# Attention loop written out, TensorE's turn order changed, maxima signalled per head, first expert's weights split inside the attention stage

## The diff under test

The loop becomes 64 written-out steps, and its conditions are decided when the program is built. TensorE's step begins with the transposes of the probabilities; scores of the next two steps come at the end of odd steps, values in even steps, and several lags shift. The maximum of each head signals by itself, and so do the first four transposes of a step (`ptransA_done`). K and Q transposes alternate. The layernorm of x2 goes from GpSimd to VectorE, and the two halves of Q are made with a tensor-tensor multiply. The first expert's split goes to GpSimd inside the loop, in 12 pieces of a copy and a subtraction each.

```diff
         def turns(eng, step, depth):
-            with eng.Fori(0, NIT) as i:
+            for i in range(NIT):
                 for s in range(SPT):
                     step(i, s)
...
         # POOL
-                    ins = pool.tensor_scalar(qT[u][:, par, :, P * q:P * q + P], q_raw[q][:, :, :],
-                                             half_of[:, par:par + 1], None, ALU.mult)
+                    ins = pool.tensor_tensor(qT[u][:, par, :, P * q:P * q + P], q_raw[q][:, :, :],
+                                             half_of[:, par:par + 1].unsqueeze(2).broadcast_to([P, NC, P]), ALU.mult)
...
+            def split_first(i, m):
+                if m < 2:
+                    part = wts[:, 0, m, :]
+                    hi = part[:, 0:MAT // 2][:, bass.ds(i * 512, 512)]
+                    lo = part[:, MAT // 2:MAT][:, bass.ds(i * 512, 512)]
+                    src = raw[m][:, bass.ds(i * 512, 512)]
...
+                pool.wait_ge(L[f"raw{m}"], landed(1))
+                pool.tensor_copy(hi, src).then_inc(S["first_split"], 1)
+                pool.wait_ge(S["first_split"], times(i * 6 + 2 * m + 1))
+                pool.nop().then_inc(S["pool_waited"], 1)
+                pool.tensor_tensor(lo, src, hi.bitcast(F32), ALU.subtract).then_inc(S["first_split"], 1)
...
+                if i is not None and s in (3, 7, 11):
+                    split_first(i, s // 4)
             turns(pool, step, DEPTH)
...
-            for m in range(3):
-                w_lo(0, 0, m)
...
         # ACT
             def exps(i, s):
-                act.wait_ge(S["max_done"], times(n + 1))
-                act.wait_ge(S["ptrans_done"], times(n - 1))
+                act.wait_ge(S["ptransB_done"], times(n - 1))
...
                 for a in range(4):
                     h = head_place(s, a)
+                    act.wait_ge(S["max_done"], times(4 * n + a + 1))
...
             def copy_ptA(i, s):
-                act.wait_ge(S["ptrans_done"], times(n + 1))
+                act.wait_ge(S["ptransA_done"], times(n + 1))
...
-            for m in range(3):
-                w_hi(0, 0, m)
...
         # DVE
                 for a in range(4):
-                    ins = dve.tensor_tensor_reduce(
+                    dve.tensor_tensor_reduce(
...
-                        accum_out=neg_max[g][:, a:a + 1])
-                ins.then_inc(S["max_done"], 1)
+                        accum_out=neg_max[g][:, a:a + 1]).then_inc(S["max_done"], 1)
...
-                for lag, task in ((3, copy_rsum_T), (11, copy_logits), (8, copy_xn_T), (5, norm_y), (6, residual),
-                                  (2, invert_sums), (6, stats2)):
+                for lag, task in ((3, copy_rsum_T), (11, copy_logits), (10, copy_xn_T), (4, norm_y), (5, residual),
+                                  (2, invert_sums), (5, stats2), (6, norm_x2)):
...
         # PE
             def step(i, s):
-                if i is not None and s % 2 == 0:
-                    scores(i, s)
-                if s % 4 == 0:
-                    TAIL[0](i, s)
-                if s % 2 == 1:
-                    next_item(pe, i, s, lambda b, k, u: rounds_copied(b, k // 2 + 1))
-                    lag_task(pe, i, s, 4, values)
-                lag_task(pe, i, s, 2, prob_transposes)
-                if s % 4 != 0:
-                    if s == 1:
-                        pe.wait_ge(S["w_T_copied"], times(1))
-                    TAIL[s % 4](i, s)
+                lag_task(i, s, 2, prob_transposes)
+                if s == 1:
+                    pe.wait_ge(S["w_T_copied"], times(1))
+                TAIL[s % 4](i, s)
                 if s % 2 == 0:
+                    lag_task(i, s, 3, values)
+                else:
+                    if i is not None and i * SPT + s + 1 < NIT * SPT:
+                        scores((i * SPT + s + 1) // SPT, (s + 1) % SPT)
                     def round_task(b, k, u):
...
```

More of the change, by code:

```diff
@@ L201, in attention_and_experts @@
         ps_xT = ps[:, 7, :]
-        PE_SEMS = ["scores_done", "ptrans_done", "pv_done", "round_done", "rsum_T_done", "rbc_done",
+        PE_SEMS = ["scores_done", "ptransA_done", "ptransB_done", "pv_done", "round_done", "rsum_T_done", "rbc_done",
                    "proj_done", "xn_T_ps_done", "logits_done", "w_T_ps_done",
@@ L215, in attention_and_experts @@
                     "silu_done", "xT_hi_done", "hT_hi_done", "y_small_done", "w_hi_done"]
-        POOL_SEMS = ["q_ln_done", "q_split", "v_bd_done", "xn_done",
+        POOL_SEMS = ["q_ln_done", "q_split", "v_bd_done",
                      "rstd1_done", "rstd2_done", "consts_done", "res_done", "pool_link", "w_lo_done", "w3_lo_done",
-                     "gate_link", "gates_done", "slot_vals_done",
+                     "gate_link", "gates_done", "slot_vals_done", "first_split",
                      "rows_read", "adds_landed", "pool_waited"]
@@ L242, in within @@
                                       "the If around it leaves the loop's register in this range")
[L244 to L250, removed]
         def last_of_tile(s, lag):
@@ L263, in turns, with lag_task @@
                 step(None, s)
[L265 to L271, removed]
+        def lag_task(i, s, lag, task):
+            at = (NIT * SPT if i is None else i * SPT) + s - lag - (SPT if i is None else 0)
+            if 0 <= at < NIT * SPT:
+                task(at // SPT, at % SPT)
         DEPTH = 11
@@ L284, in head_place, with next_item @@
             return c * 8 + (2 * (g // 2) + par) * 2 + g % 2
[L286 to L295, removed]
+        def next_item(i, s, task):
+            if i is not None and i * 2 + s // 8 + 1 < B:
+                b = i * 2 + s // 8 + 1
+                task(b, s % 8, b % 2)
         block = stack.enter_context(nc.Block())
@@ L305, in load_k @@
             def load_k(b, m):
-                sp.wait_ge(S["round_done"], times((b - 1) * 4 + m + 1))
+                sp.wait_ge(S["round_done"], times((b - 1) * 4 + 2 * m + 1))
                 sp.dma_start(k_in[m][:, :], ctx_t[b * 2 + m, :, :]).then_inc(L[f"k_in{m}"], 16)
@@ L355, in step, with load_after @@
             def step(i, s):
-                if i is not None:
[L357 to L366, removed]
+                def load_after(b, k, u):
+                    if b + 1 < B:
+                        if k in (2, 6):
+                            load_k(b + 1, k // 4)
+                        else:
+                            load_x(b + 1, k // 4)
+                        if k == 7:
+                            load_v(b + 1)
+                if s % 4 in (2, 3):
+                    next_item(i, s, load_after)
+                if i is not None:
                     if s % 4 == 3:
@@ L370, in step @@
                         sp.dma_start(x_res[q][:, :], x_t[t, :, :]).then_inc(L[f"x_res{q}"], 16)
+                if last_of_tile(s, 5):
+                    lag_task(i, s, 5, store_x2)
                 if last_of_tile(s, 6):
-                    lag_task(sp, i, s, 6, store_x2)
-                if last_of_tile(s, 7):
-                    lag_task(sp, i, s, 7, store_xn)
+                    lag_task(i, s, 6, store_xn)
             turns(sp, step, DEPTH)
@@ L448, in normalise @@
                 pool.wait_ge(S["rstd1_done"], times(b * 2 + q + 1))
-                pool.wait_ge(S["round_done"], times((b - 1) * 4 + 3 + q))
+                pool.wait_ge(S["round_done"], times((b - 1) * 4 + 2 * q + 2))
                 pool.nop().then_inc(S["pool_waited"], 1)
@@ L477, in rstd2_task @@
                 pool.tensor_tensor(rstd2[:, :], ve2[:, :], neg_half[:, :], ALU.pow).then_inc(S["rstd2_done"], 1)
[L479 to L486, removed]
             def add_bias(i, s):
@@ L492, in add_bias @@
                 pool.tensor_tensor(x_res[q][:, :], x_res[q][:, :], bias_all[:, :], ALU.add).then_inc(S["res_done"], 1)
+            def split_first(i, m):
[4 more added lines that the diff above has]
+                    src = raw[m][:, bass.ds(i * 512, 512)]
+                else:
+                    both = wts[:, 0, m, :].rearrange("p (c a n) -> p c a n", c=NF, a=2)
+                    hi, lo = both[:, bass.ds(i * 2, 2), 0, :], both[:, bass.ds(i * 2, 2), 1, :]
+                    src = raw[m][:, :].rearrange("p (c n) -> p c n", c=NF)[:, bass.ds(i * 2, 2), :]
+                pool.wait_ge(L[f"raw{m}"], landed(1))
[3 more added lines that the diff above has]
+                pool.tensor_tensor(lo, src, hi.bitcast(F32), ALU.subtract).then_inc(S["first_split"], 1)
             pool.wait_ge(S["halves_done"], times(2))
@@ L498, in step @@
             def step(i, s):
[L499 to L507, removed]
+                if last_of_tile(s, 5):
+                    lag_task(i, s, 5, rstd2_task)
+                if s % 8 in (2, 6):
+                    next_item(i, s, lambda b, k, u: (rstd1_task(b, k // 4), normalise(b, k // 4)))
+                if s % 8 == 4:
+                    next_item(i, s, lambda b, k, u: split_q(b, 0, u))
```

(121 more changed lines are left out.)

3 lines of the change are left out of this document (1 added, 2 removed).

## The computation

```python
def _L0_xattn_ref(q, k, v, W_proj, b_proj):      # k = v = ctx, WINDOW = 64
    scores = jnp.einsum('bhqd,bhkd->bhqk', qh, kh) * scale
    scores = jnp.where(dist[None, None] > WINDOW, -jnp.inf, scores)
    attn = jax.nn.softmax(scores, axis=-1)
    y = jnp.einsum('bhqk,bhkd->bhqd', attn, vh)
...
    return y @ W_proj.T + b_proj
def _L0_ffn_ref(x, Wg, W1, W3, W2):              # E = 8, F = 1024
    logits = xf @ Wg
    top_v, top_i = jax.lax.top_k(logits, TOP_K)
    top_w = jax.nn.softmax(top_v, axis=-1)
    h1 = jnp.einsum('nd,edf->enf', xf, W1)
    h3 = jnp.einsum('nd,edf->enf', xf, W3)
    y = jnp.einsum('enf,efd->end', jax.nn.silu(h1) * h3, W2)
...
x = x + _L0_xattn_ref(_layernorm(x), ctx, ctx, W_proj, b_proj)
x = x + _L0_ffn_ref(_layernorm(x), Wg, W1, W3, W2)
```

## The kernel as it stood

| what | value |
|---|---|
| time, median of 3 | 673.23 us (673.07 to 673.47) |
| the profiled execution: its time, its span | 670.42 us, 668.7 us |
| busy share: PE, DVE, ACT, POOL | 81%, 52%, 51%, 50% |
| loop and drain of the attention stage | about 18 to 238.6 us |
| 166 to 216 us: PE, DVE, ACT, POOL busy | 39.61, 35.64, 38.84, 26.84 us |
| exponentials (L630), 256 times | 112.9 us, mean 444 ns |
| masked maxima (L783), 256 times | 76.2 us, mean 352 ns |
| 66 to 216 us: ScalarE before a copy of transposes (L640), for PE | 24.6 us, 31 waits |
| the same, before exponentials (L630), for DVE's maxima | 14.5 us, 14 waits |
| split remainder on POOL (L524) in 225 to 300 us, 5 times | 24.6 us, mean 4931 ns |
| routing: last logits copied, first expert matmuls | 241.1 us, 278.4 us |

### Profiler output for the unedited kernel

One profiled execution on the slowest core, in us unless ns is written; L12 is line 12 of the kernel. 1 busy time (PEld: TensorE's weight loads), 2 busy tenths in 40 slices (PEclk: granted clock), 3 DMA queues, 4 the chain that ended last, 5 costly groups with the idle time before them and its releaser, 6 DMA issues.

```text
span 668.7 us, 17452 instructions
## 1 busy us (share of the span) xinstructions
PE 541.6 (81%) x3930; PEld 447.6 (67%) x3931; DVE 346.6 (52%) x1133; ACT 340.9 (51%) x884; POOL 334.1 (50%) x326
## 2 busy tenths in 40 slices
PE   3776877677779710889999999989999979999980
PEld 2555665565557510778888888867888858888870
DVE  4775766576677469443443543363353363333351
ACT  2886776677678700253465463453454533334340
POOL 5545365464554283273376676373475472333322
PEclk9999988889999855789999999997999979999995
DMA  7632121213210105043152645225162011111112
GB/s 225 172 88 72 41 79 55 72 41 85 66 38 32 40 16 191 27 143 97 24 179 57 212 100 152 35 75 157 24 207 45 16 31 25 32 25 25 30 16 24
DMA packets 39108, 51.34 MB, mean 77 GB/s; under 512 B 5568, under 2 KB 33728, under 8 KB 39072
## 3 DMA queue, kind: packets, MB, share of 16 engines
q1 hardware_dynamic: 31584, 40.59, 19.2%
q0 software_dynamic: 7488, 10.39, 9.1%
HBM read 41.32 MB, written 9.64 MB: 76 GB/s over the span
## 4 chain that ended last, share of the span: by engine, by line
PE 68%; issue 13%; DVE 11%; DMA 2%; ACT 2%; DVEq 1%; POOL 1%; SPq 1%; POOLq 0%; ACTq 0%
PE ps L1248 31%; PE ps L1262 10%; PE ps L1264 5%; PE ps L1306 5%; PE ps L1083 5%; PE ps L1070 3%; DVE masked L783 2%; PE ps L1099 2%; PE ps L1121 2%; PE ps L1225 1%; DMA out_dram<-y_out,add_row 1%; ACT probs L630 1%; PE ps L1215 1%; DVE row_hot L951 1%; DVE cand L900 1%
## 5 line engine op out<-in xcount | busy, mean ns | idle before, releaser
L1248 PE MATMUL ps<-wts,xT 128*128 x896 | 220.7, 403 | 4.8 <-issue 2.8
L1248 PEld LDWEIGHTS ps<-wts,xT 128*128 128x128 f32 x896 | 170.2, 193 | 40.4 <-issue 5.7
L630 ACT ACTIVATE probs<-masked,neg_max 128x192 f32<-128x192 f32 x256 | 112.9, 444 | 17.4 <-DVE neg_max L783 16.9
L1262 PE MATMUL ps<-wts,hT 128*128 x298 | 109.2, 406 | 4.4 <-DVE hT L1035 4.4
L1020 DVE TENSOR_TENSOR hidden<-ps,gated 128x512 f32<-128x512 f32 x78 | 53.1, 690 | 112.1 <-PE ps L1248 76.3
L524 POOL TENSOR_TENSOR wts<-raw,wts 128x2048 f32 (+1 forms) x17 | 86.5, 5094 | 23.6 <-ACT wts L673 15.7
L783 DVE CUSTOM_DVE_ANT_0 masked<-ps,mask 128x192 f32<-128x192 f32 x256 | 76.2, 352 | 24.2 <-issue 12.2
L1264 PE MATMUL ps<-wts,hT 128*128 x298 | 83.7, 281 | 0.0
L575 POOL DMA_INDIRECT out_dram<-y_out,add_row x39 | 62.5, 1602 | 36.4 <-POOL add_row L572 36.4
L717 ACT ACTIVATE gated<-ps 128x512 f32<-128x512 f32 x78 | 45.9, 597 | 57.1 <-PE ps L1248 56.1
L1083 PE MATMUL ps<-ident,probs 128*128 128x128 f32 x384 | 60.1, 296 | 9.2 <-DVE probs_T L793 7.9
(11 more groups left out here) (151 smaller groups left out, 830.9 us busy)
## 6 DMA issues: line engine op xcount, KB each, us to landing
raw<-in_L_ffn_W_dram SPq DMA_DIRECT2D x24, 1024.0 KB, 5.0
v_in<-in_ctx_dram SPq DMA_DIRECT2D x16, 256.0 KB, 4.0
x_in<-in_x_dram SPq DMA_DIRECT2D x16, 128.0 KB, 2.1
k_in<-in_ctx_dram SPq DMA_DIRECT2D x16, 128.0 KB, 2.7
x_res<-in_x_dram SPq DMA_DIRECT2D x16, 128.0 KB, 2.4
out_dram<-x SPq DMA_DIRECT2D x16, 128.0 KB, 1.7
xn_rows_dram<-xn SPq DMA_DIRECT2D x16, 128.0 KB, 1.8
xg<-xn_rows_dram,gather_row POOLq DMA_INDIRECT x39, 2.9
```

Of the source, the lines that this page charges most:

```text
L630: ins = act.activation(probs[g][:, a // 2, :, a % 2, :], masked[g][:, a, :].rearrange("p (j c) -> p j c", j=3), ACT.Exp, scale=-1.0, bias= ...
L1248: ins = pe.matmul(ps_h[:, m, a, :], xT[n][:, x_part, c, :], w[:, part, c, HALF * a:HALF * a + HALF], start=first or not whole, stop=last)
L1262: pe.matmul(ps_out[:, :], hT[n][:, 0, c, :], w[:, c, :, :].rearrange("p a n -> p (a n)"), start=(c == cs[0]), stop=False)
```

## On the chip

Run time went down by 7.9%.

The kernel after takes 619.21 us (median of 4, 618.22 to 620.40) against 673.15 (4 executions of before): ratio 0.921, 95% interval 0.9176 to 0.9244. The forecast was 638 with 618 to 660. The profiled execution has a span of 616.5 us.

A forecast was written before the change was run, and what follows sets the result against it. The prediction took a ring of handovers between engines, none of them full, to bound the attention stage. Its sum was 673 - 16 (round ends) - 13 (earlier maxima and copy) - 8 (routing) + 2 (interference) = 638 us, range 618 to 660.

The forecast's parts named there:

- the term of 13 us for the earlier maxima: Attention stage: exponentials start after the first of four maxima and ScalarE's copy after four of six transposes; 13 us saved.
- 16 us: Attention loop: instruction issue of 2.55 and 2.88 us around the branch goes at three round ends; 16 us saved.
- 8 us were forecast: Routing, first top-2 pass: two VectorE operations drop to 0.30 us once GpSimd's weight split leaves; 8 us saved.
- 2 us were set aside for GpSimd's interference: Attention loop: GpSimd's split pieces may interfere with VectorE there, in shorter pieces; 2 us added.
- the strongest way to a slower time (682 us): Attention loop: GpSimd's 30 us of pieces stall VectorE throughout, written-out code fetched no better; 682 us, chance of slower 0.07.
- an estimate of 0.3: Layernorm moved to VectorE: 16 times about 0.3 us, estimated from its other 256-column operations.
- The expert loop stays: Expert loop: unchanged, as the change acts on the attention stage and the routing behind it.

## Looking back

### Why the prediction was right, and where its sum was not

The forecast was 638 us with 618 to 660; the change measured 619.2 against 673.2. Direction and range held; the gain was 54 us and not 35. That the time lies in the range is in part luck: it is 1.2 us above the lower end, the term of 13 us for the earlier maxima brought nothing where it was tried, and two gains had no term: 16 us inside the loop's rounds and 14 us that came with the rest of the change.

**The main cause** is the attention stage, 41.7 us shorter in the trace (241.1 to 199.4), and in it the loop written out: that edit alone, put into the kernel before, shortened the stage by 27.5 us, to 213.6. The other 14 us come with the rest of the change (the new order of the queues, the shorter lags, the work moved between engines), and a further 9.7 us with the routing. The expert loop varies by itself, with the order of GpSimd and VectorE at each change of expert (below). With VectorE made to go first there, the totals are 654.7 us for before, 628.7 with the loop written out, 604.8 for the whole change.

**The written-out loop: right edit, but less at the round ends and as much again inside the rounds.** The prediction counted 16 us, two gaps of 2.55 and 2.88 us of instruction issue at each of three round ends. The first exponentials of steps 15, 31 and 47 lay 5.9, 7.6 and 5.7 us ahead of the next step's, against 2.6 with the loop written out: 11.4 us at the ends, not 16. The other 16 of the 27.5 us were inside the rounds, for which the prediction had no term. Steps 16 to 31 took 58.0 us in the loop and 46.9 written out, and only 5.0 of those 11.2 us were at their end. One chain at one boundary could not show this; the pace of the steps, loop against written out, does.

More than half of the inner part goes, by estimate, with TensorE's clock. In the loop of the kernel before, the granted clock was 0.50, which is 1.2 GHz, in seven stretches of 3.4 us between 66 and 203 us; with the loop written out there was one. The first of these windows lies at a round's end, where TensorE was busy 0.57 of 4.00 us; the second is the stretch that follows, kernel before (stretch, its length, then busy us of TensorE, its weight loads, VectorE, ScalarE and GpSimd with their instructions, granted clock, DMA share, GB/s):

```profile
120.40:124.40 4.00, 0.57 (x15) 0.33 (x7) 1.24 (x6) 0.61 (x3) 0.17 (x1) 1.00 0.65 159
124.50:127.80 3.30, 3.30 (x17) 2.47 (x19) 1.84 (x11) 3.30 (x15) 0.00 (x0) 0.50 0.00 0
```

What one such stretch costs shows in two groups of eight steps (steps 16 to 23 and 24 to 31) of the kernel with the loop written out and VectorE made to go first at each change of expert. The group with a stretch takes 24.9 us, the one without 23.4, with the same 246 matmuls:

```profile
59.70:84.60 24.90, 19.89 (x246) 15.97 (x246) 18.63 (x100) 20.30 (x77) 15.17 (x17) 0.93 0.26 75
84.60:108.00 23.40, 18.39 (x246) 14.72 (x246) 18.63 (x99) 20.28 (x77) 15.16 (x17) 1.00 0.28 81
```

By estimate from these rows, six stretches fewer at 1.5 us each are 9 of the 16 us. Steps 16 to 31 of the kernel before bear that out: the six steps in which its three stretches lie hold 4.4 of the 6.2 us that were inside that round. Ahead of the five stretches that do not follow a round's end TensorE was busy 1.9 to 2.3 of 4.0 us, and that the loop makes the clock fall there is not shown. What makes up the remaining 7 us, the conditions or the register arithmetic, was not tried. The Trainium skill ("Advanced Engine Details and Errata", Control Flow Timing) gives about 51 ns for a branch and 108 ns for a compare with a branch; the 2.55 and 2.88 us of issue around this loop's branch are far above what such a figure alone would lead one to count.

**The per-head maxima: a term that brought nothing where it was tried.** The prediction booked 13 us for exponentials that start after the first of four maxima and for ScalarE's earlier copy. With the maxima signalled all together again, the kernel after took 619.5 us and not 627 to 640, and its steps were as long as with four signals. ScalarE's wait for maxima rose from 1.8 to 10.6 us in 100, its wait for transposes (3.6 us) went in return, and ScalarE was busy 44.5 us of 50 all the same. Most of the waits that the 13 us were drawn from had another cause: from 66 to 166 us ScalarE waited 16.8 us for transposes and 10.4 for maxima in the kernel before, and 8.6 and 3.3 with the loop written out and no new signal, so part of the term was counted with the loop already. A sum of an engine's waits is not a sum of savings: where two waits stand in one cycle, as here, one can take the other's place. The earlier signal after four transposes was not tried by itself, nor the four signals in the old order.

**TensorE's order, which the prediction did not price.** Between 18 and 239 us TensorE in the kernel before waited 22 us for the copies of the K and Q transposes, directly ahead of the values matmuls (us in total, times, longest):

```profile
PE ps L1099 <- ACT kT L618: 11.1, 10, 1.3
PE ps L1099 <- DVE q_raw L766: 10.9, 6, 2.1
```

In the kernel after, the transposes of the probabilities lie between. With VectorE made to go first at each change of expert, putting the K and Q transposes back into their old place cost 26 us (604.8 to 630.9), 21.4 of them in the attention stage of the traces. But moving them early in the old order, with the loop written out, made the attention stage 6.2 us longer. So the new place brings something only in the new order around it; that it is the places of the copies on ScalarE and VectorE that must move with it was not tried by itself, and how much of the 14 us is TensorE's order is not shown. About 5 us of the 14 lie behind the last exponential, where the tail's lags are shorter (17.0 us from the last exponential's end to the last logits with the loop written out alone, 12.3 after).

**The routing: right.** 8 us were forecast from two VectorE operations of the top-2 search, `cand` and `choice`, at 4.48 and 4.16 us; 9.7 came. All but 0.3 us of it lie in these two and a third operation, `same`, which takes 0.30 us after and took 1.66 before:

```profile
241.45 1.66 DVE same L897
```

GpSimd's three subtractions of the first expert's split ran without a pause from 238.5 to 252.0 us there. With the split put back behind the loop, `cand` took 4.48 us again and a 256-column layernorm on VectorE 4.59 us, each until a subtraction of GpSimd's ended; the routing took 5.5 us more than after, and the attention stage, where the layernorm lies, 3.6 more behind its last exponential. The Trainium skill ("GPSIMD Engine Reference", Key points) puts this contention on VectorE instructions with two inputs in SBUF or in a two-port mode; in the same stretch a reduction with one input kept its 0.30 us, which agrees. The layernorm has one table as input too, and in which mode it ran no run shows.

**The pieces in the loop: no cost.** 2 us were set aside for GpSimd's interference, and the strongest way to a slower time (682 us) was that its pieces, estimated at 30 us, stall VectorE for all of their time. Eight steps took 22.1 us with the pieces and without them. The 12 pieces took 22.8 us of GpSimd, 0.62 for a copy and 1.28 for a subtraction. GpSimd also had less other work: its 28 halves of Q take 613 ns each as products of two tensors and took 923 ns before, and the layernorm of x2 went to VectorE. There it took 0.46 us in the mean, against an estimate of 0.3; the sum had no term for it.

**"The expert loop stays" held, but not for the reason given.** It took 390.3 and 389.5 us. At each of seven expert switches, where the next expert's weights are split, VectorE and GpSimd each subtract for one matrix, with no order between them, and the one that starts second ends only after the first; GpSimd started first at 2 of 7 switches in both traces. In the kernel with the loop written out alone it did so at all 7, and the same loop took 415.3 us, which ate nearly all of the 27.5 us that the attention stage had gained (668.2 us in all). With VectorE always first, the three loops took 374.5 to 377.3 us. By estimate from these runs the change could have come out some 29 us slower than it did (5 more switches at 5.8 us), with nothing in its diff to show for it; with VectorE always first it took 604.8 us, below the range.

### What to carry to other kernels

Price a hardware loop by the pace of its steps against the same steps written out, which takes a run, not by the gap at its end alone, and look at the granted clock of both; and split a result into stages before judging an edit, since a gain of 27 us in one stage can be hidden by a loss of 25 in another that the diff does not touch. Where VectorE and GpSimd both run long operations on SBUF with no order between them, give them one, the short one on the critical path first: here one wait brought 18 us to the kernel before and 14 to the kernel after. Moving an operation in one engine's queue can cost or gain by the order around it: here the K and Q transposes moved early cost 6.2 us in the old order, and moved back cost 21.4 in the new one.

### What was not expected of the hardware

Two independent subtractions of 128x2048 values that start up to 0.22 us apart take 2.29 us on VectorE and 6.5 to 6.8 on GpSimd when VectorE is first, and 4.6 on GpSimd and 6.5 to 6.7 on VectorE when GpSimd is. VectorE's delay of 4.4 us costs the kernel 5.8 to 7.1 us; at the switch looked at, TensorE pauses for 3.3 us and is then granted 1.2 GHz for part of the next stretch. What decides the order was not found: both start behind ScalarE's copies, and in kernels that differ only ahead of the expert loop VectorE was first at 5, 1 or 0 of 7 switches.
